# Ten zero products ahead of the first turn in place of seven, and the last FFN tile in a bank of the energies

**Profile.** One profiled execution on the slowest core, in us unless ns is written; L12 is line 12 of the kernel. 1 busy time (PEld: TensorE's weight loads), 2 busy tenths in 40 slices (PEclk: granted clock), 3 DMA queues, 4 the chain that ended last, 5 costly groups with the idle time before them and its releaser, 6 DMA issues. The chain is left out here.

```text
span 130.5 us, 1983 instructions
## 1 busy us (share of the span) xinstructions
PE 119.3 (91%) x516; PEld 59.8 (46%) x516; DVE 104.5 (80%) x241; ACT 82.1 (63%) x206; POOL 78.6 (60%) x149
## 2 busy tenths in 40 slices
PE   6699999997999999999999999997999999999620
PEld 2394455543444466545545444442444444455200
DVE  0068689999999989999999798798786976673933
ACT  0356499999998978897959796841522635034330
POOL 2018389195665994789798967678386380652110
PEclk9999999999999999999999999999999999999998
DMA  3989688898999997688989999669978885522322
GB/s 72 364 249 389 218 162 313 172 196 184 211 114 242 282 219 164 162 161 160 191 165 212 256 252 195 132 129 137 264 180 124 207 220 110 137 80 80 139 102 80
DMA packets 56986, 24.24 MB, mean 186 GB/s; under 512 B 49808, under 2 KB 52368, under 8 KB 56976
## 3 DMA queue, kind: packets, MB, share of 16 engines
q1 hardware_dynamic: 55968, 23.73, 79.3%
q10 hardware_dynamic: 1008, 0.40, 1.3%
HBM read 7.87 MB, written 4.19 MB: 92 GB/s over the span
## 5 line engine op out<-in xcount | busy, mean ns | idle before, releaser
L1060 PE MATMUL pv_ps<-pt,xt 128*128 128x512 f16 x64 | 24.3, 379 | 1.2 <-DMA xt<-x_parts 1.2
L1060 PE MATMUL ffn_ps<-w_hi,zt 128*128 128x512 f16 x64 | 24.3, 379 | 1.0 <-DVE y_rows L813 1.0
L1062 PE MATMUL pv_ps<-pt,xt 128*128 128x512 f16 x64 | 24.3, 379 | 0.0
L1062 PE MATMUL ffn_ps<-w_lo,zt 128*128 128x512 f16 x64 | 24.3, 379 | 0.0
L1061 PE MATMUL pv_ps<-pt,xt 128*128 128x512 f16 x64 | 24.3, 379 | 0.0
L1061 PE MATMUL ffn_ps<-w_hi,zt 128*128 128x512 f16 x64 | 24.3, 379 | 0.0
L337 POOL TENSOR_SCALAR zn<-y_rows,y_nm,y_rstd 128x512 f32<-128x512 f32 x16 | 16.7, 1045 | 1.9 <-issue 1.7
L515 ACT ACTIVATE z_parts<-zn 128x512 f16<-128x512 f32 x14 | 8.8, 625 | 13.3 <-POOL zn L337 13.3
L313 POOL TENSOR_SCALAR xn<-x_rows,x_nm,x_rstd 128x512 f32<-128x512 f32 x16 | 15.2, 947 | 1.4 <-issue 1.0
L343 POOL TENSOR_TENSOR norm<-sq_sum,half 128x2 f32<-128x2 f32 (+1 forms) x9 | 6.0, 664 | 15.9 <-ACT wqk_full L522 15.9
L522 ACT ACTIVATE wqk_full<-ffn_ps,f_unit 128x512 bf16<-128x512 f32 x16 | 10.8, 678 | 6.2 <-PE ffn_ps L1062 6.2
(11 more groups left out here) (122 smaller groups left out, 235.8 us busy)
## 6 DMA issues: line engine op xcount, KB each, us to landing
x_rows<-in_x SPq DMA_DIRECT2D x16, 256.0 KB, 3.4
out<-y_rows SPq DMA_DIRECT2D x15, 256.0 KB, 2.3
ctx_rows<-in_ctx SPq DMA_DIRECT2D x4, 512.0 KB, 5.3
ws_rows<-in_L_ffn_weight SPq DMA_DIRECT2D x1, 1024.0 KB, 10.6
scale_all<-in_L_ffn_scale SPq DMA_DIRECT2D x1, 256.0 KB, 10.6
xt<-x_parts SPq DMA_TRANSPOSE x16, 3.3
pt<-p_parts SPq DMA_TRANSPOSE x16, 3.2
zt<-z_parts SPq DMA_TRANSPOSE x14, 3.2
```

Source lines behind the costliest of these rows:

```text
L1060: pe.matmul(dst, lhs_hi, rhs_hi, start=start, stop=False)
L1062: return pe.matmul(dst, lhs_hi, rhs_lo, start=False, stop=stop)
```

**Starting point.**

- median of 3 runs: 131.82 us (130.58 to 131.91)
- the profiled execution's own time: 132.42 us
- its span: 130.5 us
- granted TensorE clock, mean: 0.996
- TensorE busy: 119.3 us (91%)
- VectorE busy: 104.5 us (80%)
- ScalarE busy: 82.1 us (63%)
- GpSimd busy: 78.6 us (60%)

**Computes.**

```python
def reference(x, ctx_1024, g_xattn, g_ffn, Wq, bq, Wk, bk, weight, scale):
    # x (4, 512, 512), ctx (4, 512, 256), Wq and Wk (128, 256), weight (512, 512) ternary, all float32
    def attn(logits, feats):
        query, key = einsum('bnc,dc->bnd', feats, Wq) + bq, einsum('bnc,dc->bnd', feats, Wk) + bk
        attention = softmax(einsum('bnd,bmd->bnm', query, key), axis=-1)
        return einsum('bln,bmn->blm', logits, attention)
    def ffn(x):
        out = einsum('bln,nk->blk', x, weight) * scale
        v = maximum(norm(out), 1e-7)
        out = out * (tanh(v) / (v + 1e-7))
        return out * minimum(0.99 / maximum(norm(out), 1e-7), 1.0)
    x = x + tanh(g_xattn[0]) * attn(layernorm(x), ctx_1024)
    return x + tanh(g_ffn[0]) * ffn(layernorm(x))
```

**Modification.**

`keep_busy` ahead of the first turn makes ten products of zeros (128 by 128 by 512, bfloat16) in place of seven. FFN tile 15, the last, goes to `front_ps[2]` in place of `ffn_ps[0]`; its product waits for all sixteen exponentials in place of `final` of tile 12, and its readers (`square`, `final_half`) follow it to the new bank.

```diff
--- before.py
+++ after.py
@@ -120,6 +120,10 @@
 
         def z_bank(l):
             return front_ps[l - (T - 2)]
+
+
+        def ffn_bank(n):
+            return front_ps[2] if n == B * T - 1 else ffn_ps[n % 3]
 
         w_turn_bank = ffn_ps[0]
         w_max_bank = ffn_ps[2]
@@ -519,7 +523,7 @@
                 act.wait_ge(ffn_done, n + 1)
                 if n > 1:
                     act.wait_ge(sq_done, n - 1)
-                act.activation(squares[:, l % 2, :], ffn_ps[n % 3][:, :], ACT.Square, scale=f_unit[:, 0:1],
+                act.activation(squares[:, l % 2, :], ffn_bank(n)[:, :], ACT.Square, scale=f_unit[:, 0:1],
                                accum_out=sq_sum[:, b, l:l + 1]).then_inc(sq_done, 1)
 
             def tanh_o(b, h):
@@ -810,14 +814,14 @@
             def final(b, l):
                 n = T * b + l
                 dve.wait_ge(f_done, n + 1)
-                dve.scalar_tensor_tensor(out=y_rows[b % 2][:, l, :], in0=ffn_ps[n % 3][:, :], scalar=f_all[:, b, l:l + 1],
+                dve.scalar_tensor_tensor(out=y_rows[b % 2][:, l, :], in0=ffn_bank(n)[:, :], scalar=f_all[:, b, l:l + 1],
                                          in1=y_rows[b % 2][:, l, :], op0=ALU.mult, op1=ALU.add).then_inc(final_done, 1)
 
 
             def final_half(b, l, h):
                 n, c = T * b + l, slice(h * N // 2, (h + 1) * N // 2)
                 dve.wait_ge(f_done, n + 1)
-                dve.scalar_tensor_tensor(out=y_rows[b % 2][:, l, c], in0=ffn_ps[n % 3][:, c], scalar=f_all[:, b, l:l + 1],
+                dve.scalar_tensor_tensor(out=y_rows[b % 2][:, l, c], in0=ffn_bank(n)[:, c], scalar=f_all[:, b, l:l + 1],
                                          in1=y_rows[b % 2][:, l, c], op0=ALU.mult, op1=ALU.add).then_inc(final_done, 1)
 
             def weights_max():
@@ -1148,10 +1152,12 @@
                     pe.wait_ge(w_lo_done, T)
                 if n == 1:
                     pe.wait_ge(exp_done, 2 * T)
-                if n > 2:
+                if n == B * T - 1:
+                    pe.wait_ge(exp_done, T * B)
+                elif n > 2:
                     pe.wait_ge(final_done, n - 2)
                 for j in range(T):
-                    last = split_product(ffn_ps[n % 3][:, :], zt[:, l, j, :], zt[:, l, T + j, :], w_hi[:, j, :], w_lo[:, j, :],
+                    last = split_product(ffn_bank(n)[:, :], zt[:, l, j, :], zt[:, l, T + j, :], w_hi[:, j, :], w_lo[:, j, :],
                                          j == 0, j == T - 1)
                 last.then_inc(ffn_done, 1)
 
@@ -1167,7 +1173,7 @@
                 pe.transpose(w_max_bank[:, 0:P], w_max_row[:, :], ident[:, :]).then_inc(w_max_turned, 1)
 
             pe.wait_ge(warm_done, 1)
-            keep_busy(7, pv_ps[0])
+            keep_busy(10, pv_ps[0])
             pe.wait_ge(ident_done, 2)
             turn_ctx(0, 0)
             turn_ctx(0, 1)
```

**Estimate beforehand.** The prediction took TensorE to bound most of the kernel. From 131.8 us it took 1.0 us at the front and 1.0 us at the end, giving 129.8 us, range 128.6 to 131.1.

**Outcome.** Change in run time: -1.4%.

| | before | changed |
|---|---|---|
| median, 18 runs each | 131.93 us (130.58 to 133.03) | 129.88 us (128.84 to 131.88) |
| ratio, 95% interval | | 0.986 [0.9837, 0.9883] |
| profiled execution, its span | 132.42 us, 130.5 us | 131.88 us, 130.0 us |
| granted TensorE clock, mean | 0.996 | 0.997 |
| TensorE, VectorE busy | 119.3, 104.5 us | 119.1, 105.1 us |

The kernel became 1.4% faster (1.2 to 1.6%).

The account below looks back on a forecast made before the run.

Parts of the forecast that it names:

- The end: 1.0 us counted: Last FFN tile: no more 0.99 us wait for the first FFN final on VectorE; tile through store move up, 1.0 us.
- seven products with a hole behind them leave the clock down: Before the turns: 1.09 us idle after the zero products, clock up only near 9.9 us; ten products leave no hole.
- turns over near 7.7 us, 2 us sooner: Twenty context turns on TensorE: mostly at the upper clock level, over near 7.7 us, 2 us sooner.
- 1.0 us of it counted to reach the end: Front's lead: only part reaches the kernel's end, counted as 1.0 us (0 to 1.8).
- The reason given for a loss: Front, VectorE: copies keys only behind statistics of tiles that DMA brings, with just 0.70 us of idle time to lose.
- The other reason given: Middle, 20 to 40 us: VectorE is busy for 19.91 of 20 us, so not all the front's lead passes.
- The way to the other side: DMA queue: sooner front changes where transposes and loads meet; one or two more waits give 133 us; slower given 0.04.

**Why the prediction was right, and which of its steps missed.**

The forecast was 129.8 us, 2.0 us under the kernel before, from a sum of 1.0 us at the front and 1.0 us at the end. The kernel takes 129.88 us against 131.93 us, ratio 0.986 [0.9837, 0.9883]. The main cause is twofold, and each half was timed alone: the last FFN tile no longer waits for a bank (0.93 us; ratio 0.993 [0.9898, 0.9961]), and most turns of the contexts run at TensorE's upper clock level (0.73 us; ratio 0.9945 [0.9908, 0.9981]). Both together measured 1.95 us on the same chip (ratio 0.9853 [0.9805, 0.9902]), near their sum of 1.66 us. The front's half is the less certain: the ratio leaves out the three longest of ten executions, and with them the means differ by 0.25 us only; but with the new bank in place ten products against seven took 130.92 against 131.75 us with nothing left out (ratio 0.9922, about 0.987 to 0.998).

**The end: 1.0 us counted, right.** The forecast took the 0.99 us for which TensorE waited for the first of two FFN finals, and held that nothing else stood in the way. From the square of FFN tile 14 to the square of tile 15, the last, it is 2.59 us in all three profiles that have the new bank and 3.73 or 3.74 us in all five that have the old one: 1.15 us, the same whatever happened ahead of it. It is a little over 0.99 us because the tile starts 0.22 us behind the last product of tile 14 with the new bank and 1.37 us behind it with the old one. It is the surer half because the path behind that wait is a single chain: product, square, norm, factor, final, store.

**The front: that seven products with a hole behind them leave the clock down, and ten without one bring it up sooner, right.** With seven products TensorE then idled 1.09 us and the twenty turns ran at 0.215 us each, the level of 1.2 GHz. With no products at all eighteen of them did too, the clock came up near 9.4 us, and the time was unchanged (ratio 0.9987 [0.9949, 1.0025]). With ten products it came up between 6.4 and 6.8 us in four profiles, in one of them (6.4 us) across a hole of 0.24 us. Whether the hole or the number of products decides was not tested, as no kernel had seven without a hole. The profile's clock row shows a granted clock of 1.00 for all of these stretches; only the spacing of the starts tells the levels apart. The Trainium skill, "TensorE: Matmul & The Clock Gate", section "Part 1: The HAM clock gate", gives start-to-start times of back-to-back products: 106.7 and 426.7 ns for 128 and 512 columns at the low level and 55.6 and 215.7 ns at the high one. The trace agrees: products of 512 columns start 0.43 us apart at the front and 0.22 us apart later. The turns are float32 and take twice the time that the Trainium skill gives for 128 columns, 0.215 and 0.109 us. The same section of the Trainium skill says that the transition moves by some 500 ns either way from run to run; here it lay near 8.9, 9.9 and 10.1 us in three profiles with seven products, 1.2 us from first to last, a little more than that.

**The front: turns over near 7.7 us, 2 us sooner, missed.** That time has room for no turn at the lower level. They were over at 8.4 to 8.9 us, against 9.5 to 10.0 us with seven, so the projections start 1.1 us sooner (the mean of four profiles with ten is 8.63 us, of three with seven 9.74 us), not 2 us. Two to six of the first eight turns still ran at the lower level, and in two of the four profiles the engine then waited 0.36 or 0.47 us for the second context.

**The front: 1.0 us of it counted to reach the end; measured 0.73 us (0.25 to 1.2), or 0.83 us with the new bank in place.** That the number was near is partly luck, by two errors that cancel: a lead of 2 us where there was 1.1 us, and half of it lost where, by the times, two thirds to three quarters reached the end. Neither of the two pairs of profiles compared in the kernel's own order of work shows that lead in the middle; it is the timed executions that show the gain. The reason given for a loss was partly right: VectorE's copy of the keys stands behind statistics of tiles that the DMA brings. In one execution of the changed kernel VectorE waited 1.60 and 0.56 us for such tiles, ScalarE stood 4.06 us for the two gate values, and the first energies started at 15.43 us, no sooner than with seven products and equally late loads (15.37 us). The other reason given, that VectorE's full stretch from 20 to 40 us would cap the lead, was wrong where it could be tested. With the copies moved ahead of the statistics and the gates behind x, ten products against seven kept a lead of 1.30 us from 14 us up to 30 us, with VectorE busy for 19.96 of the 20 us from 20 to 40 us, and 1.06 us of it were left at the last tiles; up to 0.29 us of it came from a first turn that with seven had to wait for its context. The kernel was 1.4% faster with ten than with seven in that order (0.9 to 1.9%), where it is 0.55 to 0.8% in its own; the intervals touch or overlap, so that the lead passes better there is shown by single profiles and not by the times. A busy engine whose own work starts sooner by the same amount did not hold this lead up. The order itself gained nothing clear of noise: with seven products it cost 0.4%, with ten the ratio was 0.99 against 0.9945 in the kernel's own order, with overlapping intervals, and its profile reached the last tiles at the same time as the changed kernel's (120.74 and 120.77 us).

**The way to the other side, 133 us by more waits for transposes, did not happen.** The one wait for a DMA transpose of x near 92 us was there in the changed kernel's first profile (1.19 us, 1.16 us before) and absent in its second. Of eight profiles three have it, one with seven products and two with ten, and their executions were 0.5 to 2.0 us above the medians of their kernels. What decides whether it comes was not tried, so a part of the timed differences at the front may be how often it comes.

**What to carry to other kernels.**

Let work that is to bring TensorE's clock up last until the real work begins: here seven zero products with 1.1 us of idle time behind them were worth as little as none, and three more, up to the landing of the load, were worth some 0.7 us. On the last chain of a kernel look for a tile that waits for a buffer's reader while a bank whose reader has long finished lies free; here the gain was the whole wait, whatever the middle did. A lead at the front passes only as far as no engine stands, in its fixed order, in front of a load that this lead does not speed up; but moving work out of such an order has its own price, here, in the profiles, as much as it won.

**What the runs showed of the hardware.**

Loads issued at the same place of the program landed up to 1.7 us apart: VectorE, waiting for it, took up x tile 1 at 9.26 us in one execution and at 10.94 us in another, of kernels that differ only in three products of zeros, and the FFN gate, 0.5 KB, took 6.9 to 9.3 us from issue to landing in eight profiles. That is more than the whole front effect. So one profile of each kernel (the same product at 30.34 us with the change and at 30.17 us before) could not show the gain that the timed runs did. A pair in which that tile was taken up at the same time, with the copies moved ahead of the statistics, could (30.51 us with ten products and 31.81 us with seven).

The clock row of the kernel before read 1.00 from 1.2 to 5.4 us, while its products of 512 columns started 0.43 us apart, the lower level: a granted clock of 1.00 did not tell that TensorE ran at the upper one.
